# Readerless matmuls in the first stage, and blank rows from an eight-row tile in nine transfers

## The diff under test

Three things. `fill` issues matmuls of 512 columns into a bank, with no reader: two in chunk 1, three and four in chunk 2, and eight ahead of the first masked scores. The wait for the mask, which the fillers read, moves from behind `project(1, 2)` to chunk 1. The blank rows come from a tile of eight rows a partition, laid over the experts' work room, which is written by two memsets as before, now of 1,056 and 8 elements a partition. They are sent in eight transfers of 1,024 rows and one of 128, of which two are issued between chunk 2's and chunk 3's slot transfers and two between chunk 3's keys and queries.

```diff
--- before.py
+++ after.py
@@ -69,6 +69,8 @@
 XR = 4
 
 AWAKE = 14
+FILL = {1: (0, 2), 2: (3, 4)}
+FILL_FIRST = 8
 FIRSTS = (1, 2, 4, E)
 XB_SLOTS = 3
 LATE_FROM = (B - LAG) * NG
@@ -127,7 +129,6 @@
         upto = sb("upto", [P, E, E])
         iota_o = sb("iota_o", [P, NO])
         row_base = sb("row_base", [P, NO])
-        blank = sb("blank", [P, ROW])
         wqp, wkp = sb("wqp", [P, D]), sb("wkp", [P, D])
         nhalf = sb("nhalf", [P, CB])
 
@@ -138,6 +139,7 @@
         rest = sb("rest", [P, 2, 2 * CT])
         keys_room = sb("keys_room", [P, 2 * NO * F])
         work_room = sb("work_room", [P, 2 * F + (XR + FR + 2) * D])
+        blank = work_room[:, 0:TB * ROW].rearrange("p (r c) -> p r c", c=ROW)
         qst = sb("qst", [P, NC, HALF, CT], BF16)
         kst = keys_room[:, 0:NC * HALF * CT // 2].bitcast(BF16).rearrange("p (i h t) -> p i h t", i=NC, h=HALF)
         vaug = sb("vaug", [P, B, H, VW])
@@ -294,6 +296,11 @@
             sp.dma_start(bg_s[:, :], across(bg)).then_inc(bias_in, 16)
 
 
+            def blank_rows(i):
+                n = TB if i < E else 1
+                sp.dma_start(rows_d[i * T:i * T + n * P, :].rearrange("(p r) c -> p r c", p=P),
+                             blank[:, 0:n, :]).then_inc(blank_in, 16)
+
             def put(kind, i):
 
                 part, split, dst = ((kpart, K_PART, kst), (qpart, Q_PART, qst))[kind]
@@ -311,15 +318,17 @@
 
             for i in range(NC):
                 put(0, i)
+                if i + 1 == NC:
+                    blank_rows(2)
+                    blank_rows(3)
                 put(1, i)
+                if i + 2 == NC:
+                    sp.wait_ge(blank_ok, 1)
+                    blank_rows(0)
+                    blank_rows(1)
             sp.dma_start(wo_s[:, :], Wo).then_inc(wo_in, 16)
             sp.dma_start(wg_s[:, :], Wg).then_inc(wg_in, 16)
 
-
-            def blank_rows(i):
-                r0, n = (i * T // 2, TB // 2) if i < 2 * E else (SPARE, 1)
-                sp.dma_start(rows_d[r0:r0 + n * P, :].rearrange("(p r) c -> p r c", p=P),
-                             blank[:, :].unsqueeze(1).broadcast_to([P, n, ROW])).then_inc(blank_in, 16)
 
             def up_weights(e):
                 sp.dma_start(w1t[:, e, :], W1[e]).then_inc(w_in[e], 16)
@@ -332,10 +341,9 @@
                 sp.dma_start(b2t[:, 0:E, :], b2.unsqueeze(0).broadcast_to([P, E, D])).then_inc(bias_e_in, 16)
 
 
-            later = [(blank_rows, i) for i in range(2 * E + 1)]
+            later = [(blank_rows, i) for i in range(4, E + 1)]
             for e in range(E):
                 later += [(up_weights, e), (down_weights, e)]
-            sp.wait_ge(blank_ok, 1)
             for move, i in later:
                 move(i)
             expert_biases()
@@ -417,8 +425,8 @@
             link(nc.gpsimd.memset(vaug[:, :, :, HD:VW], 0.0))
             nc.gpsimd.memset(vaug[:, :, :, HD:HD + 1], 1.0).then_inc(vzero_ok, 1)
 
-            link(nc.gpsimd.memset(blank[:, :], 0.0))
-            nc.gpsimd.memset(blank[:, R_ID:R_ID + 1].bitcast(U32), AWAY).then_inc(blank_ok, 1)
+            link(nc.gpsimd.memset(blank[:, :, :], 0.0))
+            nc.gpsimd.memset(blank[:, :, R_ID:R_ID + 1].bitcast(U32), AWAY).then_inc(blank_ok, 1)
 
             iota(earlier[:, 0, :], [[T // P, E]])
             nc.gpsimd.memset(onesb[:, :], 1.0)
@@ -457,7 +465,7 @@
                 if name == "scatter":
 
                     if b == 0:
-                        pool.wait_ge(blank_in, 16 * (2 * E + 1))
+                        pool.wait_ge(blank_in, 16 * (E + 1))
                     pool.wait_ge(weight_ok, b + 1)
                     pool.wait_ge(slot_ok, b + 1)
                     nc.gpsimd.indirect_dma_start(out=rows_d, out_offset=bass.IndirectOffsetOnAxis(ap=slot[:, b:b + 1], axis=0),
@@ -933,16 +941,27 @@
                               start=True, stop=True, tile_position=(0, r * VW))
                 last.then_inc(pv_ok, 1)
 
+            def fill(n, to=bS[0]):
+
+                for _ in range(n):
+                    mm(to[:, :], identb[:, :], flat(maskS[:, :, :]), start=True, stop=True)
+
             pe.wait_ge(ident_ok, 1)
             transpose_context(0)
             for i in range(NC):
                 project(0, i)
+                if i in FILL:
+                    fill(FILL[i][0])
                 transpose_input(i)
                 if i + 1 < NC:
                     transpose_context(i + 1)
+                if i == 1:
+                    pe.wait_ge(mask_ok, 1)
+                if i in FILL:
+                    fill(FILL[i][1])
                 project(1, i)
                 if i + 2 == NC:
-                    pe.wait_ge(mask_ok, 1)
+                    fill(FILL_FIRST)
                     masked_scores(0)
                     masked_scores(1)
             masked_scores(2)
@@ -1072,8 +1091,7 @@
                         last.then_inc(down_ok, 1)
 
 
-            for _ in range(AWAKE):
-                mm(bM0[:, :], identb[:, :], flat(maskS[:, :, :]), start=True, stop=True)
+            fill(AWAKE, bM0)
             used = load_used(pe)
             tiles_from(0, ALWAYS)
             with pe.If(used > ALWAYS - E):
```

## The program it belongs to

```python
q, k, v = layernorm(x) @ Wq, ctx @ Wk, ctx @ Wv + bv          # 16 heads of 8
scores = q @ k^T / sqrt(8), kept where j < i or i == j == 0
x = x + softmax(scores) @ v @ Wo + bo
g = softmax(layernorm(x) @ Wg + bg);  e = argmax(g)           # 8 experts
x = x + g[e] * (silu(layernorm(x) @ W1[e] + b1[e]) @ W2[e] + b2[e])   # 128 -> 512 -> 128
```

## Baseline

| what | value |
|---|---|
| median of 3 runs | 144.6 us (130.44, 144.6 and 149.85) |
| profiled execution, its own time | 131.28 us |
| its span | 129.2 us |
| mean granted TensorE clock | 0.966 |
| TensorE matmul busy | 109.5 us (85%) |
| VectorE, GpSimd, ScalarE busy | 77.8, 67.2, 58.3 us |
| chain that ended last | TensorE 66%, VectorE 11%, DMA 7%, GpSimd 6% |
| `rows_out<-blank` | 16 transfers of 264 KB (and one of 66 KB), 8.5 us from issue to landing |
| slot transfers | 48 of 64 KB, 2.0 us from issue to landing |
| first scatter starts | 70.08 us |

### Its profile

How to read it: one execution, slowest core, us unless ns; L and a number is a source line. 1 busy time by engine, 2 the same in 40 slices (tenths; PEclk the granted TensorE clock), 3 DMA queues, 4 the chain that set the end, 5 groups by cost and what they waited for, 6 DMA issues and landing times.

```text
span 129.2 us, 3254 instructions
## 1 busy us (share of the span) xinstructions
PE 109.5 (85%) x1044; PEld 76.6 (59%) x1044; DVE 77.8 (60%) x311; ACT 58.3 (45%) x159; POOL 67.2 (52%) x138
## 2 busy tenths in 40 slices
PE   0798578999999999999999999964596899999900
PEld 0564234466666666666766776652334799999900
DVE  3657664755655545668786683799743576675420
ACT  3455513800335363645546668343410755655600
POOL 5698794000275563654757868937620035545560
PEclk9999999999999999999999999998559999999996
DMA  3744434344433999999999997000116678740010
GB/s 93 199 123 132 104 102 102 102 105 102 107 95 104 236 185 196 189 202 185 167 246 326 334 344 250 6 21 26 42 44 166 174 214 236 224 68 20 4 46 8
DMA packets 29986, 18.18 MB, mean 141 GB/s; under 512 B 2531, under 2 KB 28037, under 8 KB 29969
## 3 DMA queue, kind: packets, MB, share of 16 engines
q1 hardware_dynamic: 29328, 16.90, 56.9%
q0 software_dynamic: 640, 1.07, 2.5%
HBM read 9.36 MB, written 5.72 MB: 117 GB/s over the span
## 4 chain that ended last, share of the span: by engine, by line
PE 66%; DVE 11%; DMA 7%; POOL 6%; issue 5%; ACT 1%; SPq 1%; POOLq 0%; ACTq 0%; DVEq 0%
PE bank L921 9%; PE bank L1061 9%; PE bank L1071 8%; PE bank L919 8%; PE bank L932 7%; PE bank L962 5%; PE bank L963 5%; PE bank L909 3%; PE bank L994 3%; PE bank L902 2%; DMA rows_out<-rows,slot 2%; DMA xt<-in_x_dram 2%; POOL rstd L392 2%; PE bank L1011 2%; DMA qst<-qpart 2%
## 5 line engine op out<-in xcount | busy, mean ns | idle before, releaser
L447 POOL TENSOR_SCALAR_AFFINE_SELECT pt<-pt 128x512 f32<-128x512 f32 x32 | 20.2, 633 | 27.7 <-ACT pt L545 27.6
L660 DVE TENSOR_REDUCE nmx<-bank 128x4 f32<-128x512 f32 x32 | 22.1, 691 | 15.0 <-PE bank L921 14.5
L545 ACT ACTIVATE pt<-bank 128x512 f32<-128x512 f32 x32 | 18.8, 598 | 26.2 <-PE bank L963 26.2
L477 POOL DMA_INDIRECT out_dram<-work_room,gt x12 | 11.8, 984 | 19.3 <-DVE work_room L834 19.0
L597 ACT ACTIVATE work_room<-bank,b1t 128x128 f32<-128x128 f32 x48 | 13.7, 368 | 14.4 <-PE bank L1061 14.4
L962 PE MATMUL bank<-nmT,select_h 64*128 64x128 bf16 x128 | 17.4, 216 | 0.1
L963 PE MATMUL bank<-qst,keys_room 64*128 64x128 bf16 x128 | 17.3, 216 | 0.0
L919 PE MATMUL bank<-maskS,identb 128*128 128x512 bf16 x32 | 14.1, 441 | 1.5 <-DMA qst<-qpart 1.5
L921 PEld LDWEIGHTS bank<-keys_room,qst 64*128 64x128 bf16 x128 | 8.0, 102 | 11.0 <-issue 11.0
L921 PE MATMUL bank<-keys_room,qst 64*128 64x128 bf16 x128 | 14.1, 238 | 0.0
L932 PE MATMUL bank<-pt,vaug 128*32 128x128 f32 x256 | 13.2, 284 | 0.0
(11 more groups left out here) (137 smaller groups left out, 210.3 us busy)
## 6 DMA issues: line engine op xcount, KB each, us to landing
rows_out<-blank SPq DMA_DIRECT2D x16, 264.0 KB, 8.5
w1t<-in_L_ffn_W_dram SPq DMA_DIRECT2D x8, 256.0 KB, 5.0
w2t<-in_L_ffn_W_dram SPq DMA_DIRECT2D x8, 256.0 KB, 6.2
keys_room<-in_L_ffn_W_dram SPq DMA_DIRECT2D x8, 256.0 KB, 3.3
keys_room<-kpart SPq DMA_DIRECT2D x24, 64.0 KB, 2.0
qst<-qpart SPq DMA_DIRECT2D x24, 64.0 KB, 2.0
xt<-in_x_dram SPq DMA_DIRECT2D x4, 128.0 KB, 2.7
ct<-in_ctx_dram SPq DMA_DIRECT2D x4, 128.0 KB, 2.7
```

The costliest lines, as they stand in the source:

```text
L447: link(nc.gpsimd.affine_select(out=pt[:, n % 4, :, :], in_=pt[:, n % 4, :, :], compare_op=ALU.is_gt, fill=0.0, base=0, pattern=[[0, G], [1 ...
L477: nc.gpsimd.indirect_dma_start(out=od, out_offset=bass.IndirectOffsetOnAxis(ap=gt[:, t, R_ID:R_ID + 1].bitcast(U32), axis=0), in_=fin[:, t ...
L545: nc.scalar.activation(flat(pt[:, n % 4, :, :]), bT[n % 2][:, :], ACT.Exp, scale=SCALE).then_inc(exp_ok, 1)
L660: nc.vector.tensor_reduce(nmx[:, b, g * G:(g + 1) * G], bS[u % 2][:, :].rearrange("p (h j) -> p h j", h=G), AX_X, ALU.max, negate=True).th ...
```

## Forecast, written ahead of the run

Bounds: slot transfers issued one after another, then TensorE at its lower rate. 7 us won less 2.5 makes about 4.5, so 131.3 becomes 126.8 us; predicted median 128 us, 8 times in 10 between 124 and 142 us.

## Timing with the edit

The edit cost 2.8% of the run time.

In a first session of four executions each, the kernel after took 140.35 us in the median (134.03, 135.72, 144.98 and 145.56 us) against 137.88 us before (130.44, 131.16, 144.6 and 149.85 us). Both kernels have executions of 144 us and more; compared without them, two against two, the ratio is 1.028 (95% interval 1.016 to 1.039). The change made the kernel slower, by 2.8% in these. The profiled execution took 134.03 us with a span of 132.0 us, against 131.28 and 129.2 us before, and its mean granted clock is 0.906 against 0.966.

A forecast was written before the change was run, and what follows sets the result against it.

The forecast's parts named there:

- the fillers, the matmuls that nobody reads, have TensorE fast before the first scores: Before 17.11 us: 17 added matmuls, about 0.43 us each at 1.2 GHz, raise TensorE's rate, perhaps among the last eight.
- late first scores: At the first masked scores, 17.11 us before: the added matmuls delay them by some 2.5 us, not 4.
- the way from the first masked scores to the steady rounds of four heads shrinks: Between first masked scores and steady rounds: 16 us shrink to about 9 us; net about 4.5 us earlier.
- TensorE is busy throughout afterwards, so this is carried to the end: From the steady rounds on: TensorE stays busy, so the gain of about 4.5 us reaches the end.
- the blank rows count for 0: Blank rows in nine transfers, not 17, free the weights sooner, but no expert waits for weights: 0 us.
- the long executions of the kernel before grow rare: Whole executions: dense early work makes a late rate rise rarer, so the median falls from 144.6 to about 128 us.

## Afterwards

### Why the prediction was wrong

It forecast 128 us, from 126.8 us for an ordinary execution, and 66% for faster. Measured were 140.35 us in the median, against 137.88 us before, and 134.03 us for the profiled execution, against 131.28 us; without the executions of 144 us and more the changed kernel was 2.8% slower. The median lies inside the stated range of 124 to 142 us, but by luck: it is the middle between two executions near 135 us and two near 145 us, and no step of the prediction leads there.

The main cause: the change put four transfers that write blank rows ahead of the load of `Wo`, the matrix of the attention's output projection, in SyncE's queue, while it brought the first use of `Wo` forward, so TensorE idled for 2.46 us at 43.7 us and then ran at half the granted clock from about 46 to 59 us. With that load moved ahead of the blank transfers, and all else of the change kept, the wait and the slow stretch were gone and the kernel took 125.96 us, a ratio of 0.961 to the kernel before; its span was 124.1 us instead of 132.0.

- That the fillers, the matmuls that nobody reads, have TensorE fast before the first scores: right in what came of it, and sooner than said; the account of how was only half right. The prediction let the rate rise among the last eight fillers and charged 2.5 us for late first scores. In the trace of the changed kernel two projection matmuls took 0.60 us already at 11.69 us (1.06 us in the kernel before), after two of the 17 fillers, and the first scores started at 17.02 us, 0.1 us earlier than before: the fillers cost nothing. But they aren't all that brings the high rate. It was there ahead of the first filler in the kernel with the fillers alone (transposes of 0.39 us at 9.12 us), and in two kernels without early fillers, one with only the blank rows changed and one with only a late load of `Wo`, it was there at 9 us (0.38 us) and lost behind 2.0 us of idle time ahead of the first scores. The traced execution before, on which the prediction rested, was slow all the way to 31.5 us; that is one case and not the only one.
- That the way from the first masked scores to the steady rounds of four heads shrinks: right. A net 4.5 us was forecast; the rounds began 5.7 us earlier, at 27.54 instead of 33.22 us. With the load of `Wo` moved, 5.1 us of that were left at the end of the span.
- That "TensorE is busy throughout afterwards, so this is carried to the end": this step failed. It took TensorE's being busy in the trace before as a property of the rounds, where it was one of arrival times: `Wo` had landed 8 us before its use. The use came 5.5 us forward, which that margin would have borne; the landing came 4.8 us later as well, and the two together, 10.3 us, were more than it. What came in its place was a wait of 2.46 us and the slow stretch. Moving the load of `Wo` won 7.9 us of span, about 3 us at the wait and 4.9 us behind it.
- That the blank rows count for 0, because no expert waits for weights: the wrong reader was looked at. What stands behind the blank transfers in the queue is `Wo` first, and what waits for them on GpSimd is the first scatter of finished rows. With the fillers alone, the scatter waited 2.99 us for the old 17 transfers and the kernel took 133.83 us against 131.24. Before, the last blank transfer had landed at about 68.3 us (issued at 59.4, 8.9 us to landing) and the scatter went at 70.08 us. So the earlier blank rows were needed, and the fault was their place ahead of `Wo`. Of the 4.7 us by which `Wo` was issued later, 2.2 us are the issue of the four blank transfers; most of the rest are the transfers of key and query parts beside them, which took longer to issue.
- That the long executions of the kernel before grow rare: not shown for the change as it was, since two of four took 145 us. None of the four with the load of `Wo` moved did, against five of 13 of the kernel before on that chip; that is too few to say more.

On the cost of a short idle time, the Trainium skill ("TensorE: Matmul & The Clock Gate", section "HAM oscillation — how this bites in real kernels") says that a wait for a transfer between matmuls can bring the array back to half its clock, so that the work behind it starts slow, and prices it as the time at the low clock times one half. The traces agree on the first: slow matmuls stand directly behind waits of 2.46 and 3.10 us. The price comes out too high in both cases. By it the stretch of 13 us in the changed kernel costs an estimated 6.5 us, where those 4.9 us were measured, and the stretch of 27 us in the kernel before with a late load of `Wo` costs an estimated 13.5 us, where 10.9 us were measured (13.4 us of span, of which 2.5 us had come about when the mask matmul behind the product started, at 51.97 instead of 49.43 us). The measured numbers decide; that part of the work in these stretches isn't bound by TensorE's rate would explain it, but isn't shown.

What stays open: why some executions of the kernel before, and of the changed one, take 144 us and more. Their spans (142.6 us at a mean clock of 0.793 in two of them) match those of the kernel with the late `Wo` (142.6 us at 0.806 and, in another execution, at 0.793), so a similar slow stretch is likely, but none of them was traced.

### What to carry to other kernels

Before speeding up an engine, list what it reads first in the stage behind, and when each of these landed: the margin (8 us for `Wo` here, under 2 us for the blank rows ahead of the first scatter) must exceed what is gained and what the change delays the landing by, added up. With the 5.5 us gained alone `Wo` was in time; with 4.8 us of delay on top it wasn't. A small load that many rounds need goes to the queue ahead of bulk transfers with no early reader. And an idle time on TensorE is to be priced with the slow stretch that can follow it: 2.46 us of waiting became 7.9 us here, and 3.10 us became 13.4. Matmuls that nobody reads also served here by filling such idle time.

### What the runs showed of the hardware

- The time at the low clock behind one idle period varies widely, though TensorE works on almost without a gap: about 13 us in the changed kernel, about 27 us in the kernel before with a late `Wo`. What ends it sooner or later wasn't tested.
- A granted clock of 1.00 in the records is no proof of speed at the start of an execution. In the profiled execution before, the records read 1.00 from 20 to 25 us while the mask matmul took 0.63 us; with the blank rows alone the records read 0.50 in the same stretch, with the same 4.54 us of TensorE busy in 17 instructions. The kernel before shows mean clocks of 0.892 and 0.967 at times of 130.36 and 131.24 us. The length of equal matmuls decides: 0.63 us for the mask in both. The Trainium skill ("TensorE: Matmul & The Clock Gate", section "Seeing it yourself") warns that these clock events have been unreliable, and the traces agree.
- Six slot transfers took 3.75 us to issue in most places, but 5.43 and 4.59 us in chunk 3 of the changed kernel. The blank transfers ahead of them are not the whole reason: with the fillers alone, and no blank transfer sent yet, chunk 3's keys took 5.04 us.
